# A decoder layer in 32 tiles: two filling DMAs in place of POOL's memsets, four inputs among the constants, and new orders of every engine's list

**Trace summary.** The page is one execution under the profiler, slowest core; times in us unless marked ns, Lnnn a source line. Parts: engine busy times, 40 slices in busy tenths (PEclk is TensorE's granted clock), DMA queues, the critical chain, the costliest instruction groups (busy, mean ns, idle before and its releaser), DMA issues.

```text
span 881.7 us, 23802 instructions
## 1 busy us (share of the span) xinstructions
PE 790.0 (90%) x9655; PEld 470.7 (53%) x9655; DVE 783.3 (89%) x1503; ACT 690.0 (78%) x1331; POOL 715.8 (81%) x691
## 2 busy tenths in 40 slices
PE   2698999889999999999999999999999988998973
PEld 1244545555555655565655556655565555565432
DVE  5888899889999999999999999999999998689643
ACT  1556567778888888888888888988888888688853
POOL 4599479898999999999999999999999995456631
PEclk9889999999999999999999999999999999799998
DMA  8100121121233223333334333334322223433423
GB/s 256 29 1 14 32 51 43 43 49 45 62 62 65 61 66 66 68 75 74 75 74 74 74 73 60 72 68 68 69 62 63 56 61 68 83 71 62 101 45 78
DMA packets 125030, 57.64 MB, mean 65 GB/s; under 512 B 93044, under 2 KB 124020, under 8 KB 124920
## 3 DMA queue, kind: packets, MB, share of 16 engines
q1 hardware_dynamic: 124920, 56.12, 29.3%
HBM read 13.62 MB, written 4.19 MB: 20 GB/s over the span
## 4 chain that ended last, share of the span: by engine, by line
PE 59%; DVE 25%; ACT 5%; POOL 4%; issue 3%; SPq 2%; DMA 1%; POOLq 0%; DVEq 0%; ACTq 0%
PE ps L777 9%; PE ps L859 5%; DVE hsplit L3137 5%; DVE amax L2991 4%; DVE prob_a L3000 4%; PE ps L829 4%; PE ps L845 4%; PE ps L705 4%; PE ps L744 4%; PE ps L651 3%; PE ps L633 3%; PE ps L619 3%; PE ps L593 3%; PE ps L817 2%; PE ps L687 2%
## 5 line engine op out<-in xcount | busy, mean ns | idle before, releaser
L3056 DVE TENSOR_REDUCE rowmax<-ps 128x4 f32<-128x768 f32 x256 | 242.6, 948 | 11.9 <-PE ps L705 11.5
L1756 ACT ACTIVATE prob<-ps 128x768 f32<-128x768 f32 x256 | 207.0, 809 | 23.9 <-PE ps L744 22.2
L2536 POOL TENSOR_TENSOR hsum<-hsum,minus_half 128x32 f32<-128x32 f32 x32 | 176.4, 5512 | 5.0 <-DVE hsum L2982 5.0
L2561 POOL TENSOR_SCALAR_AFFINE_SELECT prob<-prob 128x512 f32<-128x512 f32 (+1 forms) x128 | 114.1, 892 | 61.8 <-ACT prob L1756 61.6
L2563 POOL TENSOR_SCALAR_AFFINE_SELECT prob<-prob 128x1024 f32<-128x1024 f32 (+1 forms) x128 | 112.4, 878 | 0.0
L777 PE MATMUL ps<-prob,v_pad 128*32 128x192 f32 x2048 | 97.4, 331 | 0.9 <-POOL prob L2563 0.9
L705 PE MATMUL ps<-k_rows,q_rows 31*128 31x192 f16 x1024 | 86.8, 247 | 5.0 <-DVE rowmax L3056 3.2
L744 PE MATMUL ps<-q_rows,k_rows 32*128 32x192 f16 x1024 | 86.6, 247 | 4.7 <-ACT prob L1756 4.6
L777 PEld LDWEIGHTS ps<-prob,v_pad 128*32 128x32 f32 x2048 | 60.4, 110 | 24.8 <-issue 9.8
L859 PE MATMUL ps<-wproj,hT 128*128 128x256 bf16 x512 | 62.9, 277 | 9.9 <-DMA hT<-hsplit 8.0
L829 PE MATMUL ps<-wgu,xsplitT 128*128 128x512 bf16 x256 | 67.3, 386 | 3.7 <-DVE y L3146 1.3
(11 more groups left out here) (164 smaller groups left out, 2052.7 us busy)
## 6 DMA issues: line engine op xcount, KB each, us to landing
v_swap<-v_own SPq DMA_DIRECT2D x64, 68.0 KB, 2.1
xin<-in_x SPq DMA_DIRECT2D x32, 128.0 KB, 2.3
enc<-in_ctx SPq DMA_DIRECT2D x32, 128.0 KB, 2.3
q_rows<-qk_hi SPq DMA_DIRECT2D x64, 64.0 KB, 2.1
k_rows<-qk_hi SPq DMA_DIRECT2D x64, 64.0 KB, 2.1
out<-yout SPq DMA_DIRECT2D x32, 128.0 KB, 2.7
prob<-in_w_guT SPq DMA_DIRECT2D x4, 512.0 KB, 7.4
q_rows<-qk_lo SPq DMA_DIRECT2D x32, 64.0 KB, 2.1
```

Source lines behind the costliest of these rows:

```text
L1756: copy(prob[:, 2 * c:2 * c + 2, :, :].rearrange("p u a b -> p u (a b)"), ps[:, STB:STB + 2, 0:2 * QW], ACT.Exp, scale=float(XD) ** -0.5).t ...
L2536: g.tensor_tensor(hsum[:, t.two, 1, :], hsum[:, t.two, 0, :], minus_half[:, :], ALU.pow).then_inc(S["head_pow3"], 1)
L2561: g.affine_select(out=lead, in_=lead, compare_op=ALU.is_ge, fill=0.0, base=BAND - 64 * kb, pattern=[[0, 8], [1, cut]], channel_multiplier=-1)
L3056: v.tensor_reduce(of_head[:, hq:hq + 2, 2 * row_of(ng):2 * row_of(ng) + 2], ps[:, MXB:MXB + 2, 0:2 * QW].rearrange("p j (a b) -> p j a b", ...
```

**Starting point.**

| | before |
|---|---|
| median of 3 runs | 884.52 us |
| profiled execution: its own time | 883.46 us |
| profiled execution: span | 881.7 us |
| granted PE clock, mean | 0.978 |
| PE busy | 790.0 us (90%) |
| DVE busy | 783.3 us (89%) |
| POOL busy | 715.8 us (81%) |
| ACT busy | 690.0 us (78%) |
| 0 to 20 us: share of the DMA engines in use | 0.81 |
| 20 to 60 us: PE busy, DVE busy, of 40 us; PE clock | 28.73 us, 34.73 us; 0.83 |
| last 102 us: PE busy, DVE busy | 76.38 us, 63.54 us |
| L3137 on the chain of waits, three starts in a row | 406.92, 430.39, 453.85 us |
| L3137, mean of one in the last 102 us | 1281 ns |
| POOL's power L2536 (128x32), mean of one | 5512 ns |

**Reference program.**

```python
x = layernorm(x + attn(x))                 # 16 heads of 16; rotary by |x|; layernorm of q and k; causal softmax
x = layernorm(x + xattn(x, ctx))           # over the transposed 64 x 256 block of a sequence: 8 heads of 8, 256 positions
x = layernorm(x + ffn(x))                  # 256 -> 2 x 1024 -> 256, weights ternary by groups of 64

def xattn(mask, encodings, ...):           # mask is x, (64, 64, 256)
    qkv = transpose(mask, (0, 2, 1)) @ w_in.T + b_in
    scores = einsum('bqhd,bkhd->bhqk', q, k) / sqrt(8), kept where |i - j| <= 64
    o = transpose(softmax(scores) @ v @ w_out.T + b_out, (0, 2, 1))
    return einsum('nit,io->not', relu(o) * encodings, w_ct) + b_ct

def ffn(x):
    gate, up = split(x @ ternary(w_gate_up).T)
    h = silu(gate) * up
    return (h * rsqrt(mean(h * h) + eps)) @ ternary(w_proj).T
```

**Patch.** Two memsets on POOL (`clear_rows`) and the DMA of the ones that waited for them are removed; two DMAs from HBM write rows 3, 7, 11, ... of `k_rows` and `q_rows`, all columns, without a wait, after the weights in the queue. The first product of `q_rows` and `k_rows` waits for them. The inputs of tiles 2 and 3 are loaded among the constants, ahead of the weights (those of tiles 0 and 1 were already). Nine of the stages get another PSUM bank. The lists of all five engines are in another order, in the start, in the repeated step and in the end, and the waits follow from the order.

```diff
-XNT_B, QK_B, V_B, QKT_B, PT0_B, PT1_B, AT_B, WO_B, MAXT_B, TR_B = 5, 7, 5, 7, 6, 6, 6, 6, 7, 7
-HF_B, Z_B, CT_B, GATE0_B, GATE1_B, UP0_B, UP1_B, DOWN_B, S_B, O_B = 6, 5, 5, 5, 5, 7, 6, 5, 5, 6
+XNT_B, QK_B, V_B, QKT_B, PT0_B, PT1_B, AT_B, WO_B, MAXT_B, TR_B = 5, 7, 5, 7, 5, 6, 6, 5, 6, 6
+HF_B, Z_B, CT_B, GATE0_B, GATE1_B, UP0_B, UP1_B, DOWN_B, S_B, O_B = 7, 7, 5, 5, 7, 6, 7, 5, 5, 6
...
             sp.dma_start(xin[:, 1, :], rows(t_in["x"], Tile(1))).then_inc(s_x[1], 16)
+            sp.dma_start(xin[:, 2, :], rows(t_in["x"], Tile(2))).then_inc(s_x[2], 16)
...
                 sp.dma_start(dst, src).then_inc(s_late, 16)
+            sp.dma_start(xin[:, 3, :], rows(t_in["x"], Tile(3))).then_inc(s_x[3], 16)
...
-            def fill_ones():
-                sp.wait_ge(s_clear, 2)
-                sp.dma_start(k_rows[31:128:32, :, :, :], t_in["ones"].rearrange("p (a b c) -> p a b c", a=3, b=4)).then_inc(s_ones, 16)
+            for rows_of, fill in ((k_rows, "k_fill"), (q_rows, "q_fill")):
+                sp.dma_start(rows_of[3:128:4, :, :, :], t_in[fill].rearrange("p (a b c) -> p a b c", a=3, b=4)).then_inc(s_fill, 16)
...
             def do_mx(t, c):
+                if t.base == 0 and c == 0:
+                    pe.wait_ge(s_fill, 32)
...
             def put_pt_ps(t, c):
                 if c == 1:
                     if t.has(7):
-                        pe.wait_ge(S["hid1"], t.back(7).at(1, 1))
+                        pe.wait_ge(S["hid0"], t.back(7).at(1, 1))
                 if c == 0:
-                    if t.has(-1):
-                        pe.wait_ge(S["s_sub"], t.back(-1).at(1, 1))
+                    if t.has(9):
+                        pe.wait_ge(S["y3"], t.back(9).at(1, 1))
                 do_pt_ps(t, c)
...
-            def clear_rows():
-                g.memset(k_rows[:, :, :, :], 0.0).then_inc(s_clear, 1)
-                g.memset(q_rows[:, :, :, :], 0.0).then_inc(s_clear, 1)
...
-            clear_rows()
             pool.wait_ge(S["x_eps"], tile[0].at(1, 1))
             do_x_pow(tile[0])
...
-            scale_weights()
-            spread_gains()
-            fold_bias()
             dve.wait_ge(s_x[tile[0].x_buf], tile[0].x_dma(1))
             do_x_stats(tile[0])
...
             dve.wait_ge(S["x_pow"], tile[0].at(1, 1))
             do_xn_nb(tile[0])
+            spread_gains()
+            scale_weights()
...
-    out["ones"] = np.ones((4, 3 * 4 * XT), np.float16)
+    out["q_fill"] = np.zeros((32, 3 * 4 * XT), np.float16)
+    out["k_fill"] = out["q_fill"].copy()
+    out["k_fill"][7::8] = 1.0
```

More of the change, by code:

```diff
@@ L386, in step @@
                     put_hT(t, 0)
+                t = at(-15)
+                if t:
+                    put_out(t)
+                t = at(-4)
+                if t:
+                    put_vswap(t)
+                t = at(-12)
+                if t:
+                    put_hT(t, 1)
+                t = at(-7)
+                if t:
+                    put_enc(t)
+                t = at(-10)
+                if t:
+                    put_xT(t)
             do_xload(tile[0])
@@ L596, in put_v_ps @@
             def put_v_ps(t):
+                if t.has(7):
+                    pe.wait_ge(S["y2"], t.back(7).at(1, 1))
                 do_v_ps(t)
@@ L668, in put_aT_ps @@
             def put_aT_ps(t):
+                if t.has(1):
+                    pe.wait_ge(S["qk_lo"], t.back(1).at(1, 1))
                 do_aT_ps(t)
@@ new lines, in step @@
+                t = at(-11)
+                if t:
+                    put_up_ps(t, 0)
+                t = at(-9)
+                if t:
+                    put_hf_ps(t)
+                t = at(-4)
+                if t:
+                    put_pt_ps(t, 0)
+                t = at(-9)
+                if t:
+                    put_z_ps(t)
+                t = at(-7)
+                if t:
+                    put_st(t, 0)
+                t = at(-6)
+                if t:
+                    put_mx(t, 1)
@@ new lines, in step @@
+                t = at(-1)
+                if t:
+                    put_xnT_ps(t)
+                t = at(-4)
+                if t:
+                    put_pt_ps(t, 1)
+                t = at(-11)
+                if t:
+                    put_up_ps(t, 1)
+                t = at(-6)
+                if t:
+                    put_mx(t, 2)
+                t = at(-7)
+                if t:
+                    put_st(t, 1)
+                t = at(-3)
+                if t:
+                    put_s_ps(t)
@@ L1269, in _ @@
+            do_tr_ps(tile[0])
+            do_st(tile[1], 7)
             pe.wait_ge(s_rep[tile[3].buf], tile[3].dma(4))
@@ new lines, in _ @@
+            pe.wait_ge(S["qkT"], tile[7].at(1, 1))
+            do_hf_ps(tile[1])
+            do_pt_ps(tile[6], 1)
+            do_mx(tile[4], 1)
+            pe.wait_ge(s_maxrow[tile[3].buf], tile[3].dma(1))
+            do_st(tile[3], 0)
+            pe.wait_ge(S["pt0"], tile[6].at(1, 1))
+            do_xnT_ps(tile[9])
+            pe.wait_ge(S["hf"], tile[1].at(1, 1))
+            do_z_ps(tile[1])
+            pe.wait_ge(S["max"], tile[4].at(8, 2))
+            do_mx(tile[4], 2)
+            pe.wait_ge(S["exp"], tile[3].at(8, 1))
@@ new lines, in _ @@
+            do_st(tile[3], 1)
+            do_s_ps(tile[7])
+            pe.wait_ge(S["max"], tile[4].at(8, 3))
+            do_mx(tile[4], 3)
+            pe.wait_ge(S["exp"], tile[3].at(8, 2))
+            do_st(tile[3], 2)
+            do_qk_ps(tile[9])
+            pe.wait_ge(S["max"], tile[4].at(8, 4))
+            do_mx(tile[4], 4)
+            pe.wait_ge(S["exp"], tile[3].at(8, 3))
+            do_st(tile[3], 3)
+            pe.wait_ge(S["sel"], tile[2].at(2, 2))
+            do_val(tile[2], 1)
@@ new lines, in _ @@
+            pe.wait_ge(S["y2"], tile[1].at(1, 1))
+            do_v_ps(tile[8])
+            pe.wait_ge(S["sel"], tile[3].at(2, 1))
+            pe.wait_ge(S["ot"], tile[2].at(1, 1))
+            do_val(tile[3], 0)
+            pe.wait_ge(s_xT[tile[0].buf], tile[0].dma(1))
+            pe.wait_ge(S["v"], tile[8].at(1, 1))
+            do_gate_ps(tile[0], 0)
+            pe.wait_ge(S["max"], tile[4].at(8, 6))
+            do_mx(tile[4], 6)
+            pe.wait_ge(S["exp"], tile[3].at(8, 5))
+            do_st(tile[3], 5)
@@ new lines, in _ @@
+            pe.wait_ge(S["qk_lo"], tile[5].at(1, 1))
+            do_gate_ps(tile[0], 1)
+            do_aT_ps(tile[6])
+            pe.wait_ge(S["exp"], tile[3].at(8, 6))
+            do_st(tile[3], 6)
+            pe.wait_ge(S["max"], tile[4].at(8, 7))
+            do_mx(tile[4], 7)
+            pe.wait_ge(S["aT"], tile[6].at(1, 1))
+            pe.wait_ge(S["silu0"], tile[0].at(1, 1))
+            do_wo_ps(tile[6])
+            pe.wait_ge(S["exp"], tile[3].at(8, 7))
+            do_st(tile[3], 7)
@@ new lines, in _ @@
+            pe.wait_ge(S["ot"], tile[30].at(1, 1))
+            do_tr_ps(tile[30])
+            pe.wait_ge(S["exp"], tile[31].at(8, 5))
+            do_st(tile[31], 5)
+            pe.wait_ge(S["silu1"], tile[28].at(1, 1))
+            do_up_ps(tile[28], 1)
+            pe.wait_ge(S["exp"], tile[31].at(8, 6))
+            do_st(tile[31], 6)
+            pe.wait_ge(S["heads"], tile[30].at(1, 1))
+            do_up_ps(tile[28], 0)
+            pe.wait_ge(S["exp"], tile[31].at(8, 7))
+            do_st(tile[31], 7)
@@ L2221, in _ @@
-            do_exp(tile[28], 0)
+            act.wait_ge(S["pt_ps0"], tile[5].at(1, 1))
+            do_pt(tile[5], 0)
+            act.wait_ge(S["st"], tile[1].at(8, 7))
+            do_exp(tile[1], 6)
+            act.wait_ge(S["maxT_ps"], tile[2].at(1, 1))
+            do_max_hi(tile[2])
+            do_qkT(tile[6])
+            act.wait_ge(S["st"], tile[1].at(8, 8))
+            do_exp(tile[1], 7)
+            act.wait_ge(S["hf_ps"], tile[0].at(1, 1))
+            do_hf(tile[0])
+            do_xnT(tile[8])
@@ new lines, in _ @@
+            act.wait_ge(S["pt_ps1"], tile[5].at(1, 1))
+            do_pt(tile[5], 1)
+            do_y1_eps(tile[4])
+            act.wait_ge(S["z_ps"], tile[0].at(1, 1))
+            do_zr(tile[0])
+            act.wait_ge(S["centred"], tile[7].at(1, 1))
+            do_squared(tile[7])
+            act.wait_ge(S["st"], tile[2].at(8, 1))
+            do_exp(tile[2], 0)
+            act.wait_ge(S["st"], tile[2].at(8, 2))
+            do_exp(tile[2], 1)
+            act.wait_ge(S["st"], tile[2].at(8, 3))
@@ new lines, in _ @@
+            do_exp(tile[2], 2)
+            act.wait_ge(S["x1_nb"], tile[4].at(1, 1))
+            do_x1(tile[4])
+            act.wait_ge(S["st"], tile[2].at(8, 4))
+            do_exp(tile[2], 3)
+            act.wait_ge(S["xproj_ps"], tile[4].at(1, 1))
+            do_qk_hi(tile[4])
+            do_vpad(tile[4])
+            act.wait_ge(S["st"], tile[2].at(8, 5))
+            do_exp(tile[2], 4)
+            do_ot(tile[1])
+            act.wait_ge(S["st"], tile[2].at(8, 6))
+            do_exp(tile[2], 5)
@@ new lines, in _ @@
```

(96 more changed lines are left out.)

2696 lines of the change are left out of this document (1198 added, 1498 removed).

**Forecast.** The prediction took the steady stretch to be bound by PE and DVE at once, with POOL close behind. It summed 884.5 - 6 (steady tiles) - 2 (start) = 876.5 us, with a range of 865 to 888 us.

**Outcome.** The kernel now needs 2.9% less time.

| | before | after |
|---|---|---|
| median of all runs | 884.11 us (4 runs) | 859.50 us (4 runs) |
| lowest to highest | 882.63 to 887.37 | 854.88 to 866.93 |
| ratio, 95% interval | | 0.9709 (0.9662 to 0.9757) |
| profiled execution: its own time | 883.46 us | 854.88 us |
| profiled execution: span | 881.7 us | 853.2 us |

The change makes the kernel 2.9% faster, 24.6 us by the medians. The two profiled executions are 28.5 us apart. They don't stand at the same clock: the changed kernel's four runs took 854.88, 854.98, 864.02 and 866.93 us at mean granted clocks of 0.994, 0.996, 0.977 and 0.974, and its profile is of the first. The kernel before stood at 0.967 to 0.980 in the 41 runs that were made of it beside the experiments; in the 24 of them at 0.974 to 0.977 it took 883.7 to 887.2 us, where the changed kernel took 864.0 and 866.9.

The account below looks back on a forecast made before the run.

Parts of the forecast that it names:

- the two gains that the sum counts: Steady tiles: 6 us from moving two DVE operations away from POOL's powers; start: 2 us from replacing POOL's memsets by DMAs.
- In the middle PE and DVE are both full, and DVE is held 1.1 us per tile beside POOL: 250 to 450 us: PE busy 192.79 us of 200, DVE 194.81; two DVE operations lose 0.64 + 0.47 us per tile.
- Only 0.25 us per tile comes back, 6 us in all: Steady stretch: the new order gains at most what PE leaves, counted as 0.25 us for about 24 tiles.
- Both operations are held by POOL's powers: Steady stretch: DVE's 128x1024 split (1919 against 1281 ns) and 128x1 operation (625 against 153) run beside POOL's powers.
- The start gives 2 us: Start: without memsets the DVE chain begins nearly 4.8 us sooner; part goes into waits for weights, leaving 2 us.
- The end gives nothing: Ramp at the end, PE busy 76 us of the last 102: new order of unreadable sign, counted as 0.
- The strongest way to the other side: Each step: new DVE or ACT wait of 0.3 us for PE, 7 us less 2, about 890 us; slower had chance 0.22.

**Why the prediction was wrong.**

Predicted were 876.5 us (865 to 888), faster; measured 859.5. The direction was right; the two gains that the sum counts were both too small, and the holding that the first rests on was read wrongly.

- *In the middle PE and DVE are both full, and DVE is held 1.1 us per tile beside POOL.* Right for DVE: 1.11 us, of which 0.18 are left after the change. What the prediction didn't count is that POOL, called busy 22.0 us per tile, was itself held by DVE: a small power took 1534 ns in place of 545, 0.99 us per tile, and nothing of that is left.
- *Only 0.25 us per tile comes back, 6 us in all.* This is the step that failed: the term was mis-sized, and no reason stood beside it for taking 0.25 of the 0.9 us that PE left idle per tile. The step fell by 0.59 us, from 23.47 to 22.87, which is 11.8 us over the 20 steps between tiles 8 and 28 alone. Changes to one engine's list alone do lose what they give. With the split alone moved off POOL's scaling, the old kernel took 891.0 us, since DVE then waited 0.9 us per tile for ACT's tanh; with POOL's scaling moved instead, three other DVE operations were held, the step took 24.22 us and the kernel 899.7. But the new orders of all engines avoid the meetings and nearly all new waits together: DVE idles 0.71 us per tile, against 0.60.
- *Both operations are held by POOL's powers.* Wrong. The 128x1024 split was held by POOL's scaling of q and k (430.16 to 431.2 us) and the 128x1 product by a selection; in the changed kernel the split runs in 1.28 us inside POOL's power of 5.44 us. So an order doesn't have to keep the split away from the long power, which fills 5.4 us of each step.
- *The start gives 2 us.* Too little. The profiles are 9.8 us apart at tile 8. The filling DMAs alone took the old kernel from 884.9 to 880.7 us, 4.2 us (interval 2.0 to 6.5), and its profile to tile 8 is 3.2 us shorter; the memsets put back into the changed kernel cost 1.4 us up to there. The new order of the first stages had no term: DVE now takes tile 0's statistics at 2.98 in place of 18.84 us. PE's clock is a small part: the changed kernel with the split one place later has the same lists for the first tiles, had a granted clock of 0.96 up to tile 8 (0.97 before the change, 0.99 after) and was there at 237.7 us, 7.4 us sooner than before the change. How much of this is DVE's order and how much the earlier loads wasn't tried.
- *The end gives nothing.* This holds as far as the runs go. The profiles differ by 6.9 us behind tile 28, at clocks of 0.93 and 0.99. The changed kernel with the memsets put back has the same end lists, took 167.7 us there at 0.93, and the old kernel 167.3 at 0.93.
- *The strongest way to the other side was 890 us, by a new wait of 0.3 us per step.* It isn't what happened. In the old kernel re-orderings did end there: two brought a wait for the tanh (891 us), two brought new holds (897 and 900 us).

A part of the distance is luck with the clock. Two of the changed kernel's four runs stood at 0.995 and took 854.9 us; the two at 0.974 and 0.977 took 866.9 and 864.0, which is about 20 us less than the kernel before at such a clock, against 8 us predicted.

**Main cause.** The shorter repeated step, 23.47 to 22.87 us, is the largest part, and it comes from the order of DVE's and POOL's lists against each other: DVE is held 0.18 instead of 1.11 us per tile and POOL 0 instead of 0.99, with hardly any new wait in exchange. What shows it is the changed kernel with one DVE instruction, the 128x1024 split, moved by one place: the split then delays POOL's scaling, 2.10 in place of 1.06 us, on which PE waits. DVE's held time stays at 0.18 us, and still the step goes back to 23.59 us and the time to 877.8 us. So in the new lists POOL's standing still is enough to lose the gain. DVE's counts as well: two re-orderings of the old kernel that held DVE 0.64 and 0.89 us more, and POOL as before, made the step 0.58 and 0.75 us longer. The other direction was not shown: no run of the old kernel took away POOL's held time (it was 0.89 to 1.01 us in all of them, also where DVE was not held at all), so which of the new lists and bank choices are needed stays open. The second part is the start, some 7 us at the same clock up to tile 8; the going of the memsets alone gave 3 to 4 us in the old lists and 1.4 in the new. Whether the earlier loads of tiles 2 and 3 matter was not tried by itself.

**What to carry to other kernels.**

When two engines block each other, price an order by pairs: list for each engine the instructions that block the other, and see which of them overlap and which starts first. Count the held time on both engines; in the profile it stands as busy time, and it shows when an instruction's mean in one stretch is compared with its mean where it is alone. The loser pays the rest of the winner, and a small shift moves the meeting to another pair (one place in one list cost 0.71 us per step here). Don't mend one meeting alone in a full periodic schedule: held time and waits trade against each other, so place the lists of all engines together. In this one case 0.59 us per tile came back of the 1.11 that DVE was held, more than twice what the prediction allowed.

Before a difference of some microseconds is put down to an edit, compare the granted clocks: a stretch with the same lists took 160.4 and 167.7 us at 0.99 and 0.93.

**What the runs showed of the hardware.**

- A DVE operation with two SBUF operands stands still behind POOL's two-operand scaling (split 1919 against 1278 ns), and the other way round (scaling 2104 against 1058 ns, 128x1 power 1.54 against 0.55 us). Even a 128x1 operation of DVE pays the rest of a POOL selection, which has one operand (0.62 against 0.15 us).
- POOL's 128x32 power of 5.44 us does not hold DVE once it computes: the split beside it took 1278 ns.
- Two memsets of POOL, 2.66 and 2.67 us back to back, lengthened a DVE multiplication with a single SBUF tensor operand by 4.83 us; without them it took 0.35.
- The same program ran in 854.9 us at a mean granted clock of 0.995 and in 864 to 867 us at 0.975. In the profile with the memsets back PE stood at about half clock for 10 us in the ramp at the end (0.74 over 20 us, of which PE was busy 17.61); in the changed kernel's profile there was none of that. The difference between the two clocks is larger than the gain of the filling DMAs, so a change of this size needs several runs.
- In ten profiles the last stretch took 160.4 us at a granted clock of 0.99, 165.3 at 0.96, 167.2 to 168.7 at 0.93 and 177.4 at 0.86.
